# Gate stage: column sums move from GpSimd to VectorE, and the orders of TensorE, ScalarE and VectorE change

## The edit

The three GpSimd adds that built the column sums are gone; VectorE makes them with one more `tensor_reduce` over `XN`, after the second channel maximum. On TensorE `totalled_means` comes before the first turned tap, the column plane's two kinds are convolved before the row plane's, and the second image convolution comes after the LayerNorm mean and waits for the centring (`centred`), as both use bank 0. On VectorE piece 2 is quantised before the second half is applied, piece 3 and the next quarter's piece 0 are interleaved ahead of the gate. ScalarE's list follows. In the last quarter the variance and the spread of the feed-forward's first chunk stand between taps of `plane_tiles(q, 1, 0)`, piece 3 is turned back after it, and the wait for the last kept scan weights (`cw_kept`) moves from before the first up-matmul to the first down-matmul.

```diff
--- before.py
+++ after.py
@@ -803,29 +803,32 @@
             if j == 0:
                 pe.wait_ge(bands_loaded, N_BANDS)
                 pe.wait_ge(cw_kept, q + 1)
+            else:
+
+                pe.wait_ge(centred, q * 2 + 3)
             for i in range(NT):
                 for kind in range(2):
                     mm = nc.tensor.matmul(conv_bank(j)[:, i * TT:(i + 1) * TT], view(stat, (j * 2 + kind) * NT + i, [0, P], parts=TT),
                                           hwband[:, kind, :], start=kind == 0, stop=kind == 1)
             mm.then_inc(hw_conv, 1)
 
-        def plane_tiles(q, plane, *kinds):
-
-
+        def plane_tiles(q, plane, kind, taps=range(KS)):
+
+            kinds = (kind,) if 0 in taps else ()
             n = CT * QB
-            if kinds[0] == 1:
+            if kinds == (1,):
                 if plane == 0:
                     pe.wait_ge(mean_kept, q + 1)
                 else:
                     pe.wait_ge(stat_ready, q * 2 + 2)
-            for kind in kinds:
+            if kinds:
                 pe.wait_ge(pooled[kind][plane], q + 1)
-                for t in sorted(range(KS), key=lambda t: t != PAD):
-                    d = t - PAD
-                    lo, hi = max(0, -d), min(H, H - d)
-                    src = view(pool, (kind * 2 + plane) * PN + (lo + d) * SLOTS * QB, [SLOTS * QB, hi - lo], [1, n])
-                    nc.tensor.matmul(banks[2 - plane][:, lo * n:hi * n], band[:, kind * KS + t, PAD:PAD + P], src,
-                                     start=t == PAD and kind == 1, stop=False)
+            for t in sorted(range(KS), key=lambda t: t != PAD)[taps.start:taps.stop]:
+                d = t - PAD
+                lo, hi = max(0, -d), min(H, H - d)
+                src = view(pool, (kind * 2 + plane) * PN + (lo + d) * SLOTS * QB, [SLOTS * QB, hi - lo], [1, n])
+                nc.tensor.matmul(banks[2 - plane][:, lo * n:hi * n], band[:, kind * KS + t, PAD:PAD + P], src,
+                                 start=t == PAD and kind == 1, stop=False)
 
         def plane_halo(q, plane):
 
@@ -852,24 +855,26 @@
             turn_back(pe, q, 1)
             turn_piece(pe, q, 3)
             image_conv(q, 0)
+            totalled_means(q)
             turn_taps(q, 0)
-            totalled_means(q)
+            plane_tiles(q, 0, 1)
             turn_max(q, 1)
-            plane_tiles(q, 0, 1)
-            image_conv(q, 1)
-            turn_taps(q, 1)
-            plane_tiles(q, 1, 1)
-            pe.wait_ge(hw_relu, n + 2)
-            ln_mean(pe, n + 2)
             turn_back(pe, q, 2)
             if not last:
                 turn_piece(pe, q + 1, 0)
             plane_tiles(q, 0, 0)
+            ln_mean(pe, n + 2)
+            turn_taps(q, 1)
+            plane_tiles(q, 1, 1)
+            image_conv(q, 1)
             if last:
+                plane_tiles(q, 1, 0, range(0, 2))
+                pe.wait_ge(hw_relu, n + 2)
+                ln_var(pe, nb(0))
+                plane_tiles(q, 1, 0, range(2, 4))
+                ln_spread(pe, nb(0))
+                plane_tiles(q, 1, 0, range(4, KS))
                 turn_back(pe, q, 3)
-                ln_var(pe, nb(0))
-                plane_tiles(q, 1, 0)
-                ln_spread(pe, nb(0))
                 turn_taps(q, 2)
                 plane_halo(q, 0)
                 plane_halo(q, 1)
@@ -900,25 +906,10 @@
 
     b_split, up_ready, gelu_done, hidden_ready, down_done, x2_ready = (
         sem("b_split"), sem("up_ready"), sem("gelu_done"), sem("hidden_ready"), sem("down_done"), sem("x2_ready"))
-    TREE = 3 * CT * QB * H
+    TREE = 0
     cmax_half = sem("cmax_half")
 
     def gate_gpsimd(pool_eng):
-        def row_sums(q):
-
-            def values(w, *pairs):
-                return view(XN, w, [W, CT * QB * H], *pairs)
-
-            one = Steps(pool_eng, "pool_step", q * 2)
-            pairs = [view(gate, k, [3 * H, CT * QB], [3, H]) for k in range(3)]
-            dst = view(pool, 0, [1, CT * QB], [SLOTS * QB, H])
-            one.did(nc.gpsimd.tensor_tensor(view(gate, 0, [3, CT * QB * H], [1, 3]), values(0, [2, 3]), values(1, [2, 3]), ALU.add))
-            one.wait()
-            nc.gpsimd.tensor_tensor(dst, pairs[0], pairs[1], ALU.add)
-            one.did(nc.gpsimd.tensor_tensor(view(gate, 2, [3, CT * QB * H]), view(gate, 2, [3, CT * QB * H]), values(W - 1), ALU.add))
-            one.wait()
-            nc.gpsimd.tensor_tensor(dst, dst, pairs[2], ALU.add).then_inc(pooled[0][0], 1)
-
         def channel_total(q):
             half = slice(TC, 2 * TC)
             pool_eng.wait_ge(normed, normed_by(q * 2 + 1))
@@ -941,8 +932,6 @@
             n = q * 2
             ln_sqtotal(pool_eng, n + 1)
             channel_total(q)
-            pool_eng.wait_ge(edges_cleared, 16)
-            row_sums(q)
             pool_eng.wait_ge(cmean_ready, n + 2)
             if last:
                 pool_eng.wait_ge(x1_ready, 1)
@@ -952,7 +941,6 @@
             ln_sqtotal(pool_eng, n + 2)
             if not last:
                 second_total(q + 1)
-                pool_eng.wait_ge(x1_ready, q + 1)
 
         total(0)
         ln_sqtotal(pool_eng, 0)
@@ -994,29 +982,31 @@
             spread_inverse(act, q, 2)
             spread_scale(act, q, 1)
             ln_std(act, n + 1, 1)
+            spread_scale(act, q, 2)
             keep_weights(act, q, 1)
             keep_turned(act, q, 3)
             image_relu(q, 0)
-            image_relu(q, 1)
-            spread_scale(act, q, 2)
+            if not last:
+                keep_turned(act, q + 1, 0)
+            keep_weights(act, q, 2)
+            ln_square(act, n + 2)
             spread_inverse(act, q, 3)
-            ln_square(act, n + 2)
-            spread_scale(act, q, 3)
             if last:
-                keep_weights(act, q, 2)
-                keep_weights(act, q, 3)
+                image_relu(q, 1)
+                spread_scale(act, q, 3)
                 ln_std(act, nb(0), 0)
                 image_gate(q)
+                keep_weights(act, q, 3)
                 plane_act(q, 0)
                 plane_act(q, 1)
             else:
-                keep_turned(act, q + 1, 0)
+                spread_inverse(act, q + 1, 0)
+                spread_scale(act, q, 3)
+                image_relu(q, 1)
+                spread_scale(act, q + 1, 0)
                 image_gate(q)
-                keep_weights(act, q, 2)
-                spread_inverse(act, q + 1, 0)
                 keep_weights(act, q, 3)
                 plane_act(q, 0)
-                spread_scale(act, q + 1, 0)
                 plane_act(q, 1)
                 ln_std(act, n + 2, 1)
                 keep_turned(act, q + 1, 1)
@@ -1080,11 +1070,12 @@
         def norm_end(q, j):
             ln_apply(dve, q * 2 + j, XN[:, :, j * TC:(j + 1) * TC])
 
-        def pool_columns(q):
-
+        def pool_columns(q, kind):
+
+            op = ALU.max if kind else ALU.add
             v = view(XN, 0, [HW, CT * QB], [W, H], [1, W])
-            dst = view(pool, 2 * PN, [1, CT * QB], [SLOTS * QB, H])
-            nc.vector.tensor_reduce(dst, v, AX.X, ALU.max).then_inc(pooled[1][0], 1)
+            dst = view(pool, 2 * kind * PN, [1, CT * QB], [SLOTS * QB, H])
+            nc.vector.tensor_reduce(dst, v, AX.X, op).then_inc(pooled[kind][0], 1)
 
         def pool_rows(q, kind):
 
@@ -1148,29 +1139,30 @@
             quant_scaled(dve, nc.vector, q, 1)
             keep_mean(q, 0)
             ln_rstd(dve, q * 2 + 1)
+            quant_halves(dve, q, 2)
+            quant_codes(dve, q, 2)
             norm_end(q, 1)
             keep_max(q, 0)
             dve.wait_ge(edges_cleared, 16)
             dve.wait_ge(normed, normed_by(q * 2 + 1))
-            pool_columns(q)
+            pool_columns(q, 1)
+            keep_mean(q, 1)
+            quant_scaled(dve, nc.vector, q, 2)
             channel_max(q, 1)
-            keep_mean(q, 1)
+            pool_columns(q, 0)
             pool_rows(q, 1)
             keep_max(q, 1)
             pool_rows(q, 0)
-            quant_halves(dve, q, 2)
-            quant_codes(dve, q, 2)
-            quant_largest(dve, q, 3)
-            quant_scaled(dve, nc.vector, q, 2)
             if last:
                 ln_centre(dve, nb(0), xchunk(0))
             else:
                 norm_start(q + 1, 0)
-            quant_halves(dve, q, 3)
-            quant_codes(dve, q, 3)
-            quant_scaled(dve, nc.vector, q, 3)
+            quant_largest(dve, q, 3)
             first, second, product, update = gate_steps(dve, q)
             if last:
+                quant_halves(dve, q, 3)
+                quant_codes(dve, q, 3)
+                quant_scaled(dve, nc.vector, q, 3)
                 ln_rstd(dve, nb(0))
                 ln_apply(dve, nb(0), D[:])
                 dve.wait_ge(back_turned, NQ * QP + RING)
@@ -1179,12 +1171,15 @@
                 first()
             else:
                 quant_largest(dve, q + 1, 0)
+                quant_halves(dve, q, 3)
```

(9 more changed lines are left out.)

## The program it belongs to

```python
def _zpool(x, axis):
    return jnp.stack([jnp.mean(x, axis=axis), jnp.max(x, axis=axis)], axis=1)

def _gate(p2, conv_w, conv_b, bn_w, bn_b, bn_rm, bn_rv, i):
    y = lax.conv_general_dilated(p2, conv_w, window_strides=(1, 1), padding=[(3, 3), (3, 3)], ...)[:, 0] + conv_b[0]
    y = (y - bn_rm[i]) * lax.rsqrt(bn_rv[i] + BN_EPS) * bn_w[i] + bn_b[i]
    return jax.nn.sigmoid(jnp.maximum(y, 0.0))

g_hw = _gate(_zpool(x, 1), ..., 0)
g_ch = _gate(_zpool(x, 3), ..., 1)
g_cw = _gate(_zpool(x, 2), ..., 2)
gate = (g_hw[:, None, :, :] + g_ch[:, :, :, None] + g_cw[:, :, None, :]) * (1.0 / 3.0)
return x * gate
...
x = x + _L0_conv_ref(_ln_c(x), ...)
t = t + _L0_ffn_ref(_ln_t(t), ...)        # weights quantised to MXFP4 in blocks of 32
```

## The kernel as it stood

| | |
|---|---|
| time, median of 3 runs | 1723.32 us |
| the profiled execution: time, span | 1722.6 us, 1720.7 us |
| busy over the whole span: PE, DVE, ACT, POOL | 1565.1, 1193.8, 490.1, 262.0 us |
| quarter q = 1, 104.96 to 175.32 us: length | 70.36 us |
| busy in it: PE, DVE, ACT, POOL | 46.37, 62.10, 27.27, 24.32 us |
| granted PE clock in it | 0.74 |
| last quarter, from its first centring to the first feed-forward matmul | 245.85 to 305.16 us |

### Its profile

The page is one execution under the profiler, slowest core; times in us unless marked ns, Lnnn a source line. Parts: engine busy times, 40 slices in busy tenths (PEclk is TensorE's granted clock), DMA queues, the critical chain, the costliest instruction groups (busy, mean ns, idle before and its releaser), DMA issues.

```text
span 1720.7 us, 24962 instructions
## 1 busy us (share of the span) xinstructions
PE 1565.1 (91%) x8954; PEld 1495.5 (87%) x8954; DVE 1193.8 (69%) x1741; ACT 490.1 (28%) x735; POOL 262.0 (15%) x171
## 2 busy tenths in 40 slices
PE   3856768999999999899799999999999999999996
PEld 2644545889999999899789999999999999999996
DVE  5898987787787777699789998545444555554453
ACT  2334252334334343355434334111111111101110
POOL 4432424022222221100123121100000000000000
PEclk9768668999999999899889999999999999999998
DMA  7454121000000000100001010210100014444226
GB/s 175 101 130 112 46 81 39 21 1 0 0 0 0 0 0 25 38 19 18 0 1 38 20 37 19 82 41 28 46 24 24 24 62 62 62 50 62 99 19 57
DMA packets 110790, 71.59 MB, mean 42 GB/s; under 512 B 74212, under 2 KB 102806, under 8 KB 110486
## 3 DMA queue, kind: packets, MB, share of 16 engines
q1 hardware_dynamic: 105943, 70.87, 18.3%
q10 hardware_dynamic: 4800, 0.09, 0.2%
HBM read 56.70 MB, written 16.19 MB: 42 GB/s over the span
## 4 chain that ended last, share of the span: by engine, by line
PE 79%; DVE 14%; issue 3%; ACT 1%; POOL 1%; ACTq 0%; DMA 0%; DVEq 0%; POOLq 0%
PE bank L1630 42%; PE bank L1267 9%; PE bank L1277 9%; PE bank L1448 8%; PE bank L1721 4%; PE bank L827 2%; DVE S L344 1%; PE bank L276 1%; DVE SQ L336 1%; DVE gate L1104 1%; PE bank L310 1%; DVE HL L1340 1%; DVE pool L1087 1%; DVE gate L1125 1%; DVE amax L611 1%
## 5 line engine op out<-in xcount | busy, mean ns | idle before, releaser
L1630 PE MATMUL bank<-xhi,kwh 128*128 (+1 forms) x1024 | 349.9, 342 | 0.3 <-DVEq L2085 0.3
L1630 PE MATMUL bank<-xlo,kwh 128*128 (+1 forms) x1024 | 349.3, 341 | 0.0
L1630 PE MATMUL bank<-xhi,kwl 128*128 (+1 forms) x1024 | 349.0, 341 | 0.0
L2028 DVE TENSOR_TENSOR prod<-sgk,bank 128x392 f32<-128x392 f32 x128 | 71.9, 562 | 271.6 <-ACT sgk L2011 271.6
L2011 ACT ACTIVATE sgk<-bank 128x392 f32<-128x392 f32 x128 | 63.7, 498 | 530.7 <-PE bank L1985 274.5
L1630 PEld LDWEIGHTS bank<-xhi,kwh 128*128 128x128 f32 x1024 | 192.6, 188 | 0.7 <-issue 0.7
L1630 PEld LDWEIGHTS bank<-xlo,kwh 128*128 128x128 f32 x1024 | 192.4, 188 | 0.0
L1630 PEld LDWEIGHTS bank<-xhi,kwl 128*128 128x128 f32 x1024 | 192.2, 188 | 0.0
L1277 PE MATMUL bank<-HH,wq 128*128 128x392 f32 x512 | 183.6, 359 | 1.5 <-DVE HL L1340 1.5
L1267 PE MATMUL bank<-XH,wq 128*128 128x392 f32 x512 | 172.1, 344 | 1.7 <-DVE XH L1072 0.9
L1277 PE MATMUL bank<-HL,wq 128*128 128x392 f32 x512 | 173.4, 339 | 0.0
(11 more groups left out here) (218 smaller groups left out, 3132.3 us busy)
## 6 DMA issues: line engine op xcount, KB each, us to landing
cwraw<-in_L_conv_conv_w SPq DMA_DIRECT2D x16, 576.0 KB, 3.8
kraw<-in_L_ffn_w_gate SPq DMA_DIRECT2D x16, 512.0 KB, 3.4
kraw<-in_L_ffn_w_up SPq DMA_DIRECT2D x16, 512.0 KB, 4.8
y_d<-XC SPq DMA_DIRECT2D x8, 784.0 KB, 3.9
fin<-y_d SPq DMA_DIRECT2D x8, 784.0 KB, 9.4
out<-fin SPq DMA_DIRECT2D x32, 196.0 KB, 7.9
X<-in_x SPq DMA_DIRECT2D x12, 392.0 KB, 5.8
raw<-in_L_ffn_up_kernel SPq DMA_DIRECT2D x8, 512.0 KB, 5.4
```

Of the source, the lines that this page charges most:

```text
L1630: mm = nc.tensor.matmul(dst, w(t), v(t), start=t == 0 and k == 0, stop=t == n - 1 and k == 2)
L2028: nc.vector.tensor_tensor(prod[:, f, :], sgk[:, f, :], banks[2 + f][:, 0:TC], ALU.mult).then_inc(k_prod, 1)
```

## A guess before measuring

VectorE was taken to set the pace in the gate stage. From 1723.3 us, 15 us for three steady quarters and 7 us for the last were subtracted, giving 1701 us; predicted 1702 us, range 1692 to 1713 us.

## Measured

The kernel now needs 0.93% less time.

The changed kernel took 1707.39 us (median of 4 runs, 1707.29 to 1708.12) against 1723.76 us before (4 runs): ratio 0.9907, 95% interval 0.989 to 0.9924, so 16.4 us less. The two profiled executions differ by 15.2 us (spans of 1720.7 and 1705.5 us), and their traces place all of that in the gate stage: the first up-matmul moved from 305.16 us to 290.04 us, and what follows took 1415.54 us before and 1415.46 us after. The remaining 1.2 us between the medians stands in no trace.

What follows compares the result with a forecast made beforehand.

Steps and rivals of the forecast that it cites:

- the main cause: In steady quarters, GpSimd slows VectorE's adds and maxima by 7.1 us; 5.1 us come back, the reduce costs 3.4 us.
- the first term: Three steady quarters of the gate stage: 5 us less in each, 15 us in all.
- The residual collision: Steady quarters: GpSimd's next LayerNorm total still collides with VectorE's second channel maximum, for about 2 us.
- The wait for the spread: VectorE, steady quarters: piece 2's halves and codes, 2.0 us, move into the 2.12 us wait for the spread.
- The gate: VectorE, steady quarters: quantising ahead of the gate brings about 2 us more; a wait of about 3 us remains.
- The last quarter: Last quarter up to the first up-matmul: earlier centring, spread between taps and earlier scan-weight tap save 7 us.
- The way to a slower kernel: Gate stage: TensorE becomes the limit, 6 us a quarter beyond VectorE's gain, about 1728 us; chance of slower 0.04.

## Afterwards

### Why the prediction was right, and where its steps missed

The forecast was 1702 us, range 1692 to 1713 us, faster; measured were 1707.4 us. The direction and the main cause were right; both terms of the sum were too large: 15 us for the three steady quarters, where the traces show 11.4 us, and 7 us for the last, where they show 3.1 us. The split inside the first term was wrong too. Of 5 us a quarter the forecast gave 1.7 us to the moved sums (5.1 us of slowing less 3.4 us for the reduce), which brought 3.8 to 4.0 us when moved alone, and the rest to the new orders. That these errors in part cancel is luck.

**The main cause.** GpSimd's adds and VectorE's adds and maxima slow each other, and the change takes GpSimd's column sums out of the way. With the sums moved alone the kernel took 1710.7 us, 12.9 us less than before; with the new orders and the sums left on GpSimd 1714.2 us; with both 1707.4 us. In the quarter, six adds and maxima of VectorE cost 7.1 us more beside GpSimd than alone (1.99 us against 0.63 us for one of them), and the reduce that replaced GpSimd's work costs 3.41 us: with the sums alone a quarter fell from 70.4 to 66.6 us. In the traces, one of each, the new orders add nothing to this: the first feed-forward matmul started at 287.9 us with the sums alone and at 290.0 us with the whole change, and the spans were 1705.1 and 1705.5 us. The medians differ by 3.3 us the other way, within the spread of the runs with the sums alone (1706.2 to 1713.9 us).

**The residual collision.** The forecast left about 2 us of slowing beside GpSimd's LayerNorm total; it was 2.3 us (2.62 + 1.26 us for the second channel maximum, 0.97 + 0.57 us alone). Right, but it was not unavoidable. With the sums alone, the total fell beside the new reduce and cost nothing; the new order started it beside the maximum. With the reduce ahead of the maximum the kernel took 1702.2 us.

**The wait for the spread.** The forecast moved 2.0 us of quantising into a wait of 2.12 us. It fell to 0.16 us. Right.

**The gate.** This step failed. The forecast had about 2 us more from quantising ahead of the gate, a wait of some 3 us remaining, and 5 us a quarter in all. The work did leave the stretch behind the gate: in q = 1 that fell from 17.98 to 15.87 us. But VectorE's wait for the planes was 5.36, 4.17 and 5.37 us (2.85 us in all three quarters with the sums moved alone), and the steady quarters brought 11.4 us instead of 15. TensorE turns the third scan-weight tile ahead of the variance and the halo, and that tile's load stands on SyncE's queue behind twelve halo transfers. Before the change TensorE was busy with plane taps until the tile had landed; the faster list laid the wait bare, 1.65 us in q = 1, and the halo matmuls behind it took 3.00 us at a granted clock of 0.56. With that load issued first they took 1.75 us at 1.00, the gate's wait was 2.89 us, two of the quarters took 64.5 us, and the kernel 1702.1 us.

**The last quarter.** The forecast had 7 us; 3.1 us came. The apply did come 7.1 us earlier, as the spread now stands between the taps. But the end is set by a chain beside it: third scan-weight tile turned, fourth loaded (3.6 us), turned, copied by ScalarE, and only then ScalarE gives the credit that the first up-matmul waits for. The third tile stands behind all taps on TensorE, and with the variance and the spread between them that list now waits 0.94 and 1.33 us and, at a granted clock of 0.50 behind the waits, runs its last six tap matmuls in 3.46 us; the tile was turned only 3.0 us earlier than before. The second wait goes back to the same collision as the main cause: the reciprocal that the spread needs stands on VectorE behind the scaling of piece 3, which took 2.21 us beside GpSimd's next total and takes 0.63 us alone; ScalarE had the reciprocal's input ready at 276.5 us, and it started at 278.6 us. With the old orders in this quarter alone it took 53.6 us instead of 56.2 us: here the new orders cost 2.6 us, and what was gained came from the sums. Moving the wait for the kept scan weights to the first down-matmul brought nothing that the trace shows, as that credit stands behind the same copy: from the start of the fourth tile's turn to the first up-matmul passed 1.33 us before and 1.23 us after.

**The way to a slower kernel.** It had TensorE as the limit through the second image convolution and the centring; that wait was 0.73 us in q = 1. TensorE did become a limit in another place: VectorE now reads the second channel mean before the second maximum, behind the first image convolution. In the trace with only the last quarter put back, that convolution took 3.73 us in two quarters and VectorE waited 1.74 us behind it; both were 68.6 us long, against 66.1 us for the third, where it took 2.65 us. The gate's wait was also longer in them (5.3 us against 4.4 us). In one of the two the granted clock was 0.50 (1.2 GHz) over the convolution; in the other the clock row reads 1.00 at the same durations, so there the cause stays open.

### What to carry to other kernels

When two engines slow each other, ask which kinds of operation collide, and lay the unavoidable ones beside those that don't. The swap of two neighbouring instructions was worth 5.2 us here, a third of the whole change. When a list gets shorter, look at what stands just ahead of its next meeting point on every other queue, DMA queues too; a load that was never late can become the wait. And before an early finish is counted, find the other chain that releases the same instruction: seven us won on the apply gave three at the matmul.

### What the runs showed of the hardware

The collision depends on the operation. `tensor_reduce` over 3136 elements took 3.41 or 3.42 us in every trace, beside GpSimd's adds or alone; operations with both inputs in SBUF were slowed more than threefold at worst (2.15 us against 0.63 us for one of the row maxima of the kernel before, 2.21 us against 0.63 us for L656). Two inputs are not needed: in the changed kernel `tensor_scalar`, which reads one tensor, was slowed as well: that of L646 on float16 took 1.12 us beside GpSimd's add and 0.43 us alone, and that of L613 on float32 0.65 us and 0.18 us. Those on integers (L615, L650) took the same beside it as alone (0.18 and 0.43 us). The Trainium skill, page "SBUF — State Buffer", section "Who interferes with whom", says that on this chip a reduce never contends with GpSimd and that an instruction with two SBUF inputs contends with a GpSimd instruction that reads SBUF; its section "Summary: rules for kernel authors" says that the one that comes second is blocked until the first is done. The traces agree: in the changed kernel the first step of the second channel maximum (L1116) started at 120.26 us and ended at 122.88 us, 0.83 us behind the end of GpSimd's L269 (122.05 us), where it takes 0.97 us alone; L269 itself took 2.13 us where it started 0.42 us before the end of VectorE's L656, and 1.85 us beside a reduce in the kernel with the sums moved alone.

TensorE's speed was the largest difference between equal lists: the same sixteen small matmuls of the image convolution took between 1.9 and 3.7 us. In q = 1, with the same lists, they took 3.73 us at a granted clock of 0.50 throughout (1.2 GHz) with only the last quarter put back, and 2.72 us in the changed kernel, where it rose during them (0.73), both behind a stretch in which TensorE had waited 2.9 us for the normalisation. In two other cases, in q = 0 of the kernel with only the last quarter put back and in q = 0 of the one with the sums back on GpSimd, they took 3.73 us while the clock row reads 1.00, so the row does not account for every one.
